# A Mamba-2 layer and a dequantized FFN on eight cores: the first norm by chunks, and matmuls of ones at two idle places of TensorE

## What was changed

- x is loaded after norm_w, and the first weight unit between the chunks 1 and 2 of x.
- norm_w is spread over the tokens by four transposes (`norm_rows`) into a bank, and VectorE multiplies it in together with the norm's factor (`x_normed`). `h_hi` and `h_lo` are now made for a chunk at a time instead of for 128 channels at a time.
- The first two items are computed by chunks (`first_hi`), their low weight parts at the end (`first_lo`).
- TensorE multiplies ones by ones into an unused bank: 17 + 17 + 20 matmuls of 128 columns at the start, 34 + 22 around the transposes behind the layer norm (`keep_going`).
- The exponent pattern `mv`, filled before by four selections of GpSimd over up to 2,048 columns, is now spread by ScalarE (`mv_rows`) from small selections of 128 and 16 columns.
- Preparing the FFN's scales and zero terms (splitting them into bf16 parts) leaves VectorE for ScalarE and GpSimd.
- The order of the interleaved work is another on every engine; the amount of it is the same.

```diff
-            load_x(0)
-            load_x(1)
-            load_x(2)
-            load_x(3)
-            load_norm()
-            load_unit(0)
+            load_norm()
+            load_x(0)
+            load_x(1)
+            load_unit(0)
+            load_x(2)
+            load_x(3)
...
+            def first_hi(c):
+                cs = slice(c * P, (c + 1) * P)
+                pe.wait_ge(S["act_Wh"], 1)
+                pe.wait_ge(S["act_h"], c + 1)
+                for n in range(2):
+                    w = wr[:, 0, 0, n * KD * P:(n + 1) * KD * P].rearrange("p (k o) -> p k o", k=KD)
+                    for k in range(KD):
+                        pe.matmul(banks[n][:, cs], w[:, k, :], hT[:, 0, k, cs], start=(c == k == 0), stop=False)
+                pe.wait_ge(S["dve_h"], c + 1)
...
+            def first_lo(n):
+                pe.wait_ge(S["pool_Wl"], 1)
...
+                for k in range(KD):
+                    mm = pe.matmul(banks[n][:, :], w[:, k, :], hT[:, 0, k, :], start=False, stop=(k == KD - 1))
+                mm.then_inc(S["pe_proj"], 1)
+            def norm_rows():
+                pe.wait_ge(S["ld_nw"], 16)
+                pe.wait_ge(S["pool_ident"], 1)
+                for k in range(KD):
+                    mm = pe.transpose(banks[2][:, k * P:(k + 1) * P], nw[:, k:k + 1].to_broadcast([P, P]), ident[:, :])
+                mm.then_inc(S["pe_nw"], 1)
...
+            def keep_going(bank, n):
+                pe.wait_ge(S["dve_fill"], 1)
+                for _ in range(n):
+                    pe.matmul(bank[:, 0:P], onesb[:, :], onesb[:, :], start=True, stop=True)
...
+            keep_going(banks[3], 17)
+            norm_rows()
+            keep_going(banks[3], 17)
             x_channels(0)
             x_channels(1)
+            keep_going(banks[3], 20)
+            first_hi(0)
+            first_hi(1)
             x_channels(2)
             x_channels(3)
-            item(0, 0)
-            item(0, 1)
+            first_hi(2)
+            first_hi(3)
+            first_lo(0)
+            first_lo(1)
+            item(0, 2)
             steps(0)
-            item(0, 2)
...
+            keep_going(bA, 34)
             x1_transposed()
+            keep_going(bA, 22)
             x1_sums()
             gate_up(0)
...
-            def h_hi(k):
-                if k == 0:
-                    act.wait_ge(S["ld_nw"], 16)
-                act.wait_ge(S["pe_xt"], k + 1)
-                act.activation(hT[:, 0, k, :], banks[4 + k][:, :], ACT.Copy, scale=nw[:, k:k + 1]).then_inc(S["act_h"], 1)
+            def h_hi(c):
+                act.wait_ge(S["pe_xt"], c + 1)
+                act.activation(hT[:, 0, :, c * P:(c + 1) * P], banks[4 + c][:, :].rearrange("p (k t) -> p k t", k=KD), ACT.Copy
+                               ).then_inc(S["act_h"], 1)
...
+            def mv_rows(i):
+                act.wait_ge(S["dve_fill"], 4)
+                act.wait_ge(S["pool_const"], 8)
...
+            def scale_part(i):
...
+                act.activation(ssp[:, i, :], ssc[:, :], ACT.Copy).then_inc(S["act_ss"], 1)
...
             square_x(0)
             square_x(1)
+            h_hi(0)
+            split_unit(0)
+            h_hi(1)
             square_x(2)
             square_x(3)
-            split_unit(0)
-            h_hi(0)
-            h_hi(1)
             h_hi(2)
             h_hi(3)
...
-            def zero_terms():
-                dve.wait_ge(S["ld_zs"], 32)
...
-            def scale_parts():
-                dve.wait_ge(S["ld_ss"], 32)
...
-                dve.tensor_scalar(xt[:, c, :], xt[:, c, :], rs0[:, c:c + 1], None, ALU.mult).then_inc(S["dve_xn"], 1)
+                if c == 0:
+                    dve.wait_ge(S["pe_nw"], 1)
+                dve.scalar_tensor_tensor(out=xt[:, c, :], in0=xt[:, c, :], scalar=rs0[:, c:c + 1], in1=banks[2][:, :],
+                                         op0=ALU.mult, op1=ALU.mult).then_inc(S["dve_xn"], 1)
...
-                before = mv[64:P, 0, :].rearrange("r (h i) -> r h i", i=P)
-                pool.affine_select(out=before, in_=before, compare_op=ALU.is_ge, fill=ABOVE, base=-2,
-                                   pattern=[[0, HG], [1, P]], channel_multiplier=-2).then_inc(S["pool_const"], 1)
+                pool.affine_select(out=later[64:P, :], in_=later[64:P, :], compare_op=ALU.is_ge, fill=ABOVE, base=-2,
+                                   pattern=[[1, P]], channel_multiplier=-2).then_inc(S["pool_const"], 1)
```

More of the change, by code:

```diff
@@ L503, in by_parts @@
                 return mm
+            def first_hi(c):
[7 more added lines that the diff above has]
+                pe.wait_ge(S["dve_h"], c + 1)
+                for n in range(2):
+                    w = wr[:, 0, 0, n * KD * P:(n + 1) * KD * P].rearrange("p (k o) -> p k o", k=KD)
+                    for k in range(KD):
+                        pe.matmul(banks[n][:, cs], w[:, k, :], hT[:, 1, k, cs], start=False, stop=False)
+            def first_lo(n):
+                pe.wait_ge(S["pool_Wl"], 1)
+                w = wr[:, 1, 0, n * KD * P:(n + 1) * KD * P].rearrange("p (k o) -> p k o", k=KD)
+                for k in range(KD):
[4 more added lines that the diff above has]
+                pe.wait_ge(S["pool_ident"], 1)
+                for k in range(KD):
+                    mm = pe.transpose(banks[2][:, k * P:(k + 1) * P], nw[:, k:k + 1].to_broadcast([P, P]), ident[:, :])
+                mm.then_inc(S["pe_nw"], 1)
             def item(g, i):
@@ L839, in _ @@
             item(1, 2)
-            item(1, 3)
             scores(0)
             hid_tokens(0, 4)
+            item(1, 3)
             hid_tokens(0, 5)
@@ L864, in _ @@
             hid_tokens(1, 1)
+            y_diag(0, 1)
             item(2, 1)
-            y_diag(0, 1)
+            hid_tokens(1, 2)
+            decay_logs(1, 0)
             y_channels(0, 0)
-            hid_tokens(1, 2)
             item(2, 2)
             scores(1)
-            decay_logs(1, 0)
-            hid_tokens(1, 4)
             item(2, 3)
             decay_logs(1, 1)
+            hid_tokens(1, 4)
+            decay_logs(1, 2)
             item(2, 4)
-            project_out(0, 0)
             y_channels(0, 1)
             hid_tokens(1, 5)
-            decay_logs(1, 2)
+            project_out(0, 0)
+            item(2, 5)
+            project_out(0, 1)
             decay_logs(1, 3)
-            project_out(0, 1)
-            item(2, 5)
             item(2, 6)
             item(2, 7)
+            project_out(0, 2)
+            project_out(0, 3)
+            hid_tokens(1, 6)
+            item(2, 8)
             hid_tokens(1, 3)
[L886 to L889, removed]
             item(2, 9)
             item(2, 10)
+            y_past(1, 0)
             hid_tokens(2, 0)
@@ L907, in _ @@
             hid_tokens(2, 4)
-            y_diag(1, 1)
[L909 to L913, removed]
+            decay_logs(2, 0)
+            decay_logs(2, 1)
+            hid_tokens(2, 5)
+            item(3, 5)
+            decay_logs(2, 2)
+            y_diag(1, 1)
             item(3, 6)
+            project_out(1, 0)
+            decay_logs(2, 3)
             item(3, 7)
             y_channels(1, 1)
-            project_out(1, 0)
             project_out(1, 1)
-            decay_logs(2, 3)
+            y_past(2, 0)
             hid_tokens(2, 3)
-            y_past(2, 0)
-            project_out(1, 2)
+            hid_tokens(2, 6)
             item(3, 8)
-            hid_tokens(2, 6)
-            y_diag(2, 0)
             item(3, 9)
@@ L990, in _ @@
             item(g5, 7)
+            y_past(4, 0)
+            item(g5, 8)
+            item(g5, 9)
             project_out(3, 2)
+            item(g5, 10)
             hid_tokens(4, 6)
-            item(g5, 8)
             project_out(3, 3)
-            item(g5, 9)
-            item(g5, 10)
-            y_past(4, 0)
             hid_tokens(4, 7)
-            y_diag(4, 0)
             hid_tokens(g5, 0)
             item(g5, 11)
+            y_diag(4, 0)
             item(g6, 0)
@@ L1006, in _ @@
             item(g6, 2)
+            y_channels(4, 0)
             y_past(4, 1)
-            hid_tokens(g5, 4)
[L1009 to L1013, removed]
+            scores(g5)
+            y_diag(4, 1)
+            item(g6, 3)
+            decay_logs(g5, 0)
+            decay_logs(g5, 1)
+            decay_logs(g5, 2)
+            hid_tokens(g5, 4)
             item(g6, 4)
             y_channels(4, 1)
-            decay_logs(g5, 1)
-            decay_logs(g5, 2)
-            hid_tokens(g5, 5)
             project_out(4, 0)
-            decay_logs(g5, 3)
             item(g6, 5)
             project_out(4, 1)
+            decay_logs(g5, 3)
+            hid_tokens(g5, 5)
             item(g6, 6)
@@ L1405, in _ @@
-            silu(0, "h5")
+            silu(0, "C")
+            tap(0, "h7")
+            weights()
+            split_bc(0)
+            silu(0, "h4")
+            hi("p", 1, 3)
             silu_gate(0, 1)
-            silu(0, "h6")
```

(110 more changed lines are left out.)

1049 lines of the change are left out of this document (516 added, 533 removed).

## The program it belongs to

```python
h = x * rsqrt(mean(x*x, -1) + EPS) * norm_w
proj = einsum('bsd,od->bso', h, in_proj_w)            # gate, hidden + B + C, dt
hBC = silu(causal_conv(hBC, conv_w, conv_b))          # 4 taps
dt = softplus(dt + dt_bias)
Y_diag, Y_off = ...                                    # state-space mixing: 128 heads of 64, 8 groups
y = (Y_diag + Y_off + Dp * hid) * silu(gate)
y = group_rmsnorm(y) * gnorm_w
x = layernorm(x + (x + einsum('bsd,od->bso', y, out_proj_w)))
gate, up, down = ((w - zeros) * scales for each of the three int4-valued FFN weights, groups of 128)
out = layernorm(x + (x + (silu(x @ gate) * (x @ up)) @ down))
```

## Where the time went without the edit

| | before |
|---|---|
| time, median of three runs (lowest to highest) | 457.25 us (456.44 to 459.35) |
| the profiled execution's own time | 457.42 us |
| its span, slowest core (all cores) | 455.3 us (450.7 to 455.3) |
| TensorE busy with matmuls | 428.0 us, 94% of the span |
| VectorE busy | 377.9 us, 83% |
| ScalarE busy | 368.3 us, 81% |
| GpSimd busy | 368.3 us, 81% |
| mean granted TensorE clock, by core | 0.984 to 0.994 |

### Its profile

One profiled execution on the slowest core, in us unless ns is written; L12 is line 12 of the kernel. 1 busy time (PEld: TensorE's weight loads), 2 busy tenths in 40 slices (PEclk: granted clock), 3 DMA queues, 4 the chain that ended last, 5 costly groups with the idle time before them and its releaser, 6 DMA issues.

```text
span 455.3 us, 8548 instructions; the slowest of 8 cores (450.7 to 455.3 us)
## 1 busy us (share of the span) xinstructions
PE 428.0 (94%) x2890; PEld 237.1 (52%) x2890; DVE 377.9 (83%) x634; ACT 368.3 (81%) x594; POOL 368.3 (81%) x247
## 2 busy tenths in 40 slices
PE   2999999999799999999998999999999999869995
PEld 2455554565344645555554545654655555439572
DVE  3479998888977989987799878988898799965884
ACT  4689979889759899989887898999889899723540
POOL 5679785998859968998997899969999999941540
PEclk9999999999799999999999999999999999988999
DMA  8766944366573616655355556346555453263310
GB/s 209 220 187 169 230 134 118 130 201 201 165 211 113 194 41 204 225 173 167 115 186 153 191 180 228 124 127 182 177 157 157 121 181 99 69 202 111 126 64 23
DMA packets 24378, 71.32 MB, mean 157 GB/s; under 512 B 6147, under 2 KB 6957, under 8 KB 24336
## 3 DMA queue, kind: packets, MB, share of 16 engines
q1 hardware_dynamic: 24336, 70.78, 51.3%
HBM read 70.09 MB, written 0.67 MB: 155 GB/s over the span
## 4 chain that ended last, share of the span: by engine, by line
PE 69%; DVE 18%; issue 7%; ACT 2%; POOL 2%; POOLq 0%; DVEq 0%; ACTq 0%
PE bank L481 19%; PE bank L482 19%; PE bank L483 19%; PE bank L603 5%; DVE hid L1881 5%; DVE x2f L1928 1%; DVE wst L2036 1%; PE bank L650 1%; PE bank L495 1%; DVE yhl L2009 1%; PE bank L499 1%; PE bank L502 1%; PE bank L732 1%; PE bank L578 1%; DVE bank L1984 1%
## 5 line engine op out<-in xcount | busy, mean ns | idle before, releaser
L2727 POOL TENSOR_TENSOR wr<-wst,wr 128x1024 bf16<-128x1024 f32 x104 | 222.9, 2162 | 14.6 <-ACT wr L1144 14.6
L1881 DVE SCALAR_TENSOR_TENSOR hid<-bank,cparam,hid 128x511 f32<-128x511 f32 (+2 forms) x192 | 141.2, 744 | 29.7 <-ACT hid L1173 26.8
L1144 ACT ACTIVATE wr<-wst 128x1024 bf16<-128x1024 f32 x104 | 107.9, 1051 | 3.0 <-PE bank L483 1.9
L481 PE MATMUL bank<-hT,wr 128*128 128x512 bf16 (+1 forms) x304 | 108.9, 363 | 0.7 <-DVE btmp L1881 0.3
L482 PE MATMUL bank<-hT,wr 128*128 128x512 bf16 (+1 forms) x304 | 109.0, 362 | 0.0
L483 PE MATMUL bank<-hT,wr 128*128 128x512 bf16 (+1 forms) x304 | 108.9, 362 | 0.0
L2743 POOL TENSOR_TENSOR x<-x2f,x 128x512 bf16<-128x512 f32 x48 | 56.6, 1184 | 16.0 <-ACT x L1245 15.9
L1173 ACT ACTIVATE hid<-bank,cparam 128x512 f32<-128x512 f32 x64 | 49.6, 775 | 21.6 <-PE bank L483 17.0
L2734 POOL TENSOR_TENSOR mh<-mf,mh 128x512 bf16<-128x512 f32 x32 | 37.7, 1182 | 14.3 <-ACT mh L1233 14.2
L481 PEld LDWEIGHTS bank<-hT,wr 128*128 128x128 bf16 x304 | 29.7, 98 | 32.7 <-DVE hid L1881 2.7
L483 PEld LDWEIGHTS bank<-hT,wr 128*128 128x128 bf16 x304 | 29.8, 98 | 32.1
(11 more groups left out here) (272 smaller groups left out, 931.9 us busy)
## 6 DMA issues: line engine op xcount, KB each, us to landing
wst<-w_in SPq DMA_DIRECT2D x72, 512.0 KB, 4.4
wst<-w_out SPq DMA_DIRECT2D x32, 512.0 KB, 4.3
fst<-wgu SPq DMA_DIRECT2D x8, 512.0 KB, 6.6
wst<-wgu SPq DMA_DIRECT2D x6, 512.0 KB, 4.6
fw<-sgu SPq DMA_DIRECT2D x4, 512.0 KB, 8.0
wst<-wdn SPq DMA_DIRECT2D x4, 512.0 KB, 4.9
fst<-wdn SPq DMA_DIRECT2D x3, 512.0 KB, 5.0
hid<-x SPq DMA_DIRECT2D x4, 256.0 KB, 4.2
```

The source lines that it names most:

```text
L481: pe.matmul(out_ap, a_hi, b_hi, start=first, stop=False)
L1144: act.activation(wr[:, 0, n % RS, :], wst[:, r % RW, :], ACT.Copy).then_inc(S["act_Wh"], 1)
L1881: dve.scalar_tensor_tensor(out=o, in0=src, scalar=cparam[:, g, i, 3 - d:4 - d], in1=o, op0=ALU.mult, op1=ALU.add).then_inc(S[("dve_tap1", ...
L2727: pool.tensor_tensor(wr[:, 1, n % RS, :], wst[:, RAW_AT["unit", n] % RW, :], wr[:, 0, n % RS, :], ALU.subtract).then_inc(S["pool_Wl"], 1)
```

## Timing with the edit

The edit saved 1.1% of the run time.

The changed kernel takes 453.18 us against 457.57 us before, as medians of four executions each. One of the changed kernel's four was disturbed (528.67 us, with the cores of one die at a mean granted clock of 0.81 to 0.84) and is left out of every comparison from here on. The ratio to before is 0.9885 with a 95% interval of 0.9864 to 0.9906, which is 4.3 to 6.2 us; by the medians 4.7 us came off. That is inside the forecast range. Three values that lie 2.2 us apart are few, so a difference of under about 1 us from the changed kernel can't be told from none by the times alone. In the profiled executions the slowest core's span fell from 455.3 to 451.6 us.

A forecast was written before the change was run, and what follows sets the result against it. TensorE, busy for 94% of the span, was taken to bound most of the kernel, with gains only where it waits or runs at half pace. The terms 2.2 + 2.4 + 0.2 = 4.8 us gave 452.5 us, range 448.0 to 456.5 us.

The forecast's parts named there:

- the head: At the start, ones and two chunks done before the rest end both first items about 3 us earlier; 2.2 us counted.
- the clock behind the layer norm: Behind the layer norm TensorE idles and its clock falls; ones give back half of about 5 us at half clock: 2.4 us.
- everything else: Work taken off VectorE and the new order bring a few tenths, not counted beyond 0.2 us.
- The way to the other side: In the eight groups the new order makes TensorE wait for VectorE or ScalarE by 8 us in all, ending at 460.5 us.

## Review

### Why the prediction was right in its time and wrong in its sum

The forecast was 452.5 us; the time was 453.18 us, or 452.92 us as the median of the three executions that agree (451.20 to 453.44 us). The forecast was a sum of 2.2 us from the head, 2.4 us from the clock behind the layer norm and 0.2 us from everything else. One of these three terms was about right. That the sum came out is luck: a gain that had been put at nearly nothing stood in for one that didn't come.

**The main cause of the gain** is the term that was put at 0.2 us: the splitting of the FFN's scales no longer runs on VectorE. In the kernel before, five VectorE operations of 168 columns took 6.0 us in a row beside GpSimd's subtractions, where the same operations take 0.25 to 0.33 us while GpSimd is idle; TensorE waited 3.3 us for VectorE, and on five cores the granted clock fell to half (of the levels 2.4 and 1.2 GHz) for 3.4 to 6.8 us. With that splitting alone moved to ScalarE and GpSimd, in the old order and with the old head, the kernel took 453.21 us: 4.3 us off, where the whole change took 4.7 off. The forecast went by what the operations compute and not by how long they took, although the clock row of the page of before shows a 7 among the nines at that place. That GpSimd is what makes them long is shown by coincidence in two kernels, not by a run of its own: with the five back on VectorE in the changed kernel the third copy took 2.2 us on seven cores, where it came just behind a GpSimd instruction, and 0.25 us on the eighth, where the two started together and the GpSimd instruction was 0.12 us longer instead.

**The head: forecast 2.2 us won, measured lost.** The step was that ones ahead of the first items and items computed by chunks end the two first items 3 us earlier. They ended 1.0 us later on the median core (20.6 us instead of 19.6), and the first convolution started at 20.2 us instead of 17.1. x landed later behind norm_w and beside the first weight unit (first square at 5.4 us instead of 3.5), the squares of the last chunks stood behind the split of the unit in ScalarE's order, and TensorE ran dry for 2.6 us between the early ones and the first scaled chunk, and the clock that had risen on six cores fell again. Without the ones at the start the kernel took 452.29 us, no more than with them (452.92). The forecast had itself said that the last chunk's arrival bounds the gain, and then gave the gain all the same. By the second group the lateness had shrunk from 3.1 to 0.9 us. No run put the old head into the changed kernel, so what the head costs in the time is not measured. Undoing the order of the loads alone made it worse (454.88 us), as the new norm then waits 5.6 us for norm_w: the early load is the price of applying the weight by token.

**The layer norm: forecast 2.4 us, measured 1.3 to 2.1.** The step was that ones fill TensorE's idle time and the half clock behind it goes away. It did: the granted clock is 1.00 in every window from 402 to 408 us, where it had been 0.50 behind the norm on all eight cores. Without these ones the changed kernel took 455.0 us, 2.1 us more, of which 1.3 us arose between the two layer norms and the rest ahead of the first. The Trainium skill, page "TensorE: Matmul & The Clock Gate", section "HAM oscillation — how this bites in real kernels", describes a clock that falls in a wait and costs half of the slow stretch; by that, the 3.4 to 6.8 us at half clock give 1.7 to 3.4 us back at most, which is an estimate, and the 1.3 us of the stretch lie below that bound.

**The rest cost time, which the forecast did not have.** With the scale splitting alone moved, and none of the rest, the kernel was, within the spread of the executions, as fast as the changed one, which has the 1.3 us or more of the ones at the layer norm on top; so the rest of the change costs about as much as those bring. With all of the FFN's preparation moved but the old head and the old order of work, and no ones at all, the kernel took 450.5 and 450.7 us in two of its four executions, 2.3 us less than the changed kernel. In the other two, 459.4 and 461.7 us, two cores ended some 10 us behind the others, which leaves its median open. Against its one trace the changed kernel is 1.6 us behind at group 1, which is the head, and 2.6 us at the first layer norm; the ones then make 1.5 us of it good, and 1.0 us comes on top behind the last norm, where the store of the result lands after 3.0 to 3.2 us instead of 2.0 to 2.1, for a reason that no run shows. How much the new order costs alone was not run. The parts don't add up either: the same splitting put back on VectorE costs the changed kernel 1.5 us, not 4.3.

**The way to the other side** was a new order that makes TensorE wait for the other engines by 8 us. Nothing of that size came: from group 1 to group 6 the changed kernel takes 224.7 us, the one with the scale splits alone moved 224.6, and the one before 229.1. Only against the kernel with all preparation moved (221.6 us in its one trace) is it slower there, and that the order is the cause is not shown.

### What to carry to other kernels

Before moving a small operation, read how long it takes, not how large it is: one that took eight times as long as its twin, 2.06 us against 0.25, was held by something the list of waits doesn't name, and what the neighbouring engine did in that interval pointed to it. Where GpSimd works without a pause, don't leave VectorE operations between SBUF tensors in a tight chain; put them on ScalarE, or where GpSimd is idle. Matmuls of ones paid here where they reached right up to the real work behind them (1.3 us at the layer norm); with 2.6 us of idle time behind them, at the start, they brought nothing. And compare the ends of two kernels apart from their middles: here the last transfer alone shifted the end by 1.0 us.

### What the runs showed of the hardware that was not expected

- A VectorE operation can last through several GpSimd instructions, not only the one under way. With the scale splits moved and the zero terms still on VectorE, one instruction of 168 columns took 6.84 and 6.85 us on two cores and 1.05 to 1.09 us on the other six, in the same execution. The two cores ended 2.3 to 4.8 us behind the others. Why these two is not shown; in a kernel timed by its slowest core one is enough.
- Who comes first decides who is longer: the copy of 168 columns took 2.2 us where it started just behind a GpSimd instruction, and 0.25 us where both started together.
- The instruction that took 6.84 us has two SBUF inputs and is no copy (SCALAR_TENSOR_TENSOR, `zsc<-zq,zsc`), while the convolution's SCALAR_TENSOR_TENSOR with one input in PSUM kept its mean of 744 ns throughout, before and after.
- norm_w is 2 KB and took 5.1 to 6.6 us to land, by core, when it was sent for at 2.7 us behind the four chunks of x, and 1.6 to 2.3 us when it was sent for first.
- The store of the same 256 KB took 2.0 to 2.1 us on all eight cores of the kernel before and 3.0 to 3.2 us on all eight of the changed one. It keeps to one of the two within a kernel; the cause is open.
